# Written places for a kernel's side work and value products, and a wait carried by the custom instruction itself

## The chip, the core and the metric

The kernel runs on one core of a Trainium2 chip. The metric is the device time of one execution in microseconds (us); lower is better.

## What is computed

One transformer block with adaptive layer norm (inputs x of 4 batches x 1024 tokens x 128), cut to what matters here:

```
h = layernorm(x) * (1 + ca) + sa
scores = Q K^T / sqrt(8) + lambda * (tanh(Q) J) tanh(K)^T     # 16 heads of 8, causal
x = x + ga * (softmax(scores) V) Wo^T + ...
h = layernorm(x) * (1 + cb) + sb
x = x + gb * (alpha * expert(h) + (1 - alpha) * h)             # one of 8 experts per token, 128-512-128
```

## The kernel before

The attention part works in 16 groups: 4 batches (b) of 4 groups (g) of 4 heads. The batches have three bodies, "first" (b = 0), "middle" (b = 1 and 2) and "last" (b = 3). A group has 12 units, a unit being 512 (or, on the diagonal, 384, 256 or 128) queries by 128 keys, and each unit has 4 slots, one for a head. So a group is 48 slots, numbered 0 to 47, and group numbers here run from 0 to 15 over the batches.

In a slot TensorE multiplies out one tile of scores into one of three PSUM banks (line 1285, on the diagonal with a masking matmul, line 1289), and ScalarE takes its exponential into SBUF (line 1041). Four slots make a unit, and the value product of a unit (`products`, line 1259) multiplies the four exponentials with the values. A score waits for the exponential three slots before it, an exponential for the value product four units before it.

Softmax needs the row maxima ahead of the scores, so the maxima of a later group are made while a group runs: "items" stand between the score slots. An item of kind "m" is a chunk k of TensorE's maxima matmuls (line 1219, masked by line 1224) into two of four PSUM banks, which VectorE then reduces: chunks with t of 4 or more, of 640 to 1024 columns, by a custom instruction (line 1704, which stands in the trace with a short accumulator read behind it), the others by a plain reduction (line 1711). There are 22 chunks a group. Item "T" turns the maxima (line 1207 on TensorE, 1689 and the lines behind it on VectorE), and SP sends them on (line 442); the first score of the next group waits for that transfer (m_in). Items "P" prepare the next batch (projections), items "R" and VectorE's own steps "D" finish the batch before (output projection, norms, routing).

The order of items is a list (`SEQ` with insertions). The slot behind which TensorE issues each was worked out by `schedule` from `SLOT_COST`, `item_cost` and `LEAD`: items are spread so that the estimated VectorE work keeps pace with the slots. TensorE runs its list strictly in order: where an item's wait for a free bank (max_used) is not met, the scores behind it stand too. VectorE runs the items in the same order, whatever their slots.

The value product of unit u was issued `LAG` = 2 units behind, that is after slot 4u + 11 (a slot of 48 or more lies in the next group), but at the end of a batch all that were left were issued at once. The value products add up in one PSUM bank, which ScalarE empties twice a group (`evacuate`, line 1022): units 0 to 3 behind slot 23, units 4 to 11 behind slot 7 of the next group, or, for a batch's last group, at the batch's end.

When the 16 groups are done (637 us in the profile), the expert part follows: 46 tiles of sorted rows.

## Time and profile before

| what | before |
|---|---|
| time, median of 3 runs | 765.58 us (764.19 to 767.05) |
| the profiled execution: span from first to last instruction | 763.0 us; its own time is not given apart from this, and the median lies 2.6 us above the span |
| TensorE busy | 676.8 us (89%) |
| VectorE busy | 542.5 us (71%) |
| ScalarE busy | 500.7 us (66%) |
| TensorE's granted clock, mean | 0.964 of full speed, and full in all the stretches of groups 1 to 14 |

"Busy" is the time in which an engine has an instruction running. TensorE's ends are modelled and contain the way out of the array, so that its busy share overstates how full it is.

### The profile page before, as it was taken

To read this page: it belongs to the slowest core of one execution; us is meant where nothing else is said; L and a number is where in the kernel's file an instruction comes from. 1 tells how busy PE (TensorE), PEld (TensorE's weight loads), DVE (VectorE), ACT (ScalarE), POOL (GpSimd) and SP (SyncE) were. 2 spreads that over 40 slices of the span, in tenths; PEclk is the share of its full clock that TensorE was granted. 3 is DMA by queue.
4 is the path that set the end of the run, shared out by engine and by line. 5 is a ranking of instruction groups with operands and counts; after the bars stand their busy time and mean duration, and the time that the engine had idled before them with its cause. 6 is when DMAs were issued, how large, how long until landed. Compare 5 with 4: busy or idle time off the path is not lost.

```text
span 763.0 us, 15337 instructions
## 1 busy us (share of the span) xinstructions
PE 676.8 (89%) x5199; PEld 341.9 (45%) x5199; DVE 542.5 (71%) x1248; ACT 500.7 (66%) x1182; POOL 257.0 (34%) x340
## 2 busy tenths in 40 slices
PE   3668899999999998999999989999998989898793
PEld 2244334333333433444334434343443325888793
DVE  6969766887866787777667878778877802797553
ACT  1422577766768876667877676867576788666572
POOL 2006609200201843513129334120261300456643
PEclk9956899999999999999999999999999999999997
DMA  8377542333321250614304324326131463532510
GB/s 223 138 241 258 201 138 70 127 108 105 119 64 64 71 180 10 202 34 162 119 18 132 120 86 128 115 102 168 38 103 44 169 206 107 164 100 77 157 35 11
DMA packets 56213, 89.88 MB, mean 118 GB/s; under 512 B 11025, under 2 KB 26925, under 8 KB 55880
## 3 DMA queue, kind: packets, MB, share of 16 engines
q1 hardware_dynamic: 50484, 79.01, 33.2%
q0 software_dynamic: 3392, 7.90, 2.9%
q10 hardware_dynamic: 2260, 2.00, 0.9%
q8 instruction: 42, 0.69, 0.4%
q14 instruction: 35, 0.29, 0.1%
HBM read 50.07 MB, written 36.86 MB: 114 GB/s over the span
## 4 chain that ended last, share of the span: by engine, by line
PE 53%; DVE 17%; ACT 11%; DMA 6%; issue 6%; SPq 3%; ACTq 1%; POOL 1%; DVEq 0%; POOLq 0%
PE PS L1259 15%; PE PS L1219 12%; PE PS L1285 11%; ACT arenaA L1041 7%; DVE PS L1704 5%; PE PS L1347 3%; DVE block_max L1711 3%; PE PS L1336 3%; ACT arenaB L958 2%; PE PS L1289 2%; SPq L395 2%; DVE arenaB L1382 2%; PE PS L1224 1%; DMA arenaB<-r_den 1%; DVE arenaA L1382 1%
## 5 line engine op out<-in xcount | busy, mean ns | idle before, releaser
L1041 ACT ACTIVATE arenaA<-PS 128x512 f32<-128x512 f32 (+3 forms) x768 | 332.3, 497 | 142.8 <-PE PS L1289 97.1
L1704 DVE CUSTOM_DVE_ANT_0 PS<-PS,mask 128x1024 f32<-128x1024 f32 (+3 forms) x256 | 261.4, 1035 | 87.9 <-PE PS L1219 84.8
L1285 PE MATMUL PS<-arenaA 99*128 99x512 bf16 (+3 forms) x768 | 221.3, 332 | 14.6 <-ACT arenaA L1041 11.6
L1219 PE MATMUL PS<-arenaA 96*128 96x512 bf16 (+3 forms) x768 | 200.1, 337 | 19.8 <-DVE block_max L1711 7.9
L1285 PEld LDWEIGHTS PS<-arenaA 99*128 99x128 bf16 x768 | 71.5, 97 | 202.1 <-ACT arenaA L1041 143.1
L1259 PE MATMUL PS<-arenaA,Vs 128*9 128x512 f32 (+3 forms) x1536 | 158.3, 488 | 0.0
L1711 DVE TENSOR_REDUCE block_max<-PS 128x8 f32<-128x1024 f32 (+1 forms) x96 | 100.3, 1045 | 29.6 <-PE PS L1224 27.8
L1219 PEld LDWEIGHTS PS<-arenaA 96*128 96x128 bf16 x768 | 66.9, 100 | 84.8 <-DVE maxima L1704 28.2
L1289 PE MATMUL PS<-after,identb 128*128 128x128 bf16 x512 | 104.3, 221 | 0.0
L857 POOL DMA_INDIRECT out_dram<-arenaA x46 | 46.8, 1018 | 79.6 <-DVE arenaA L1382 76.7
L1090 ACT ACTIVATE arenaA<-PS,b1p 128x128 f32<-128x128 f32 x184 | 53.0, 375 | 26.1 <-PE PS L1336 26.0
L1336 PE MATMUL PS<-arenaA 128*128 128x128 f32 x368 | 51.4, 284 | 6.5 <-DVE arenaA L1827 6.4
L1347 PE MATMUL PS<-arenaA 128*128 x368 | 50.1, 281 | 1.8 <-issue 1.8
L1289 PEld LDWEIGHTS PS<-after,identb 128*128 128x128 bf16 x512 | 50.5, 99 | 2.3
L1224 PE MATMUL PS<-identb,after 128*128 128x128 bf16 x256 | 50.9, 227 | 0.0
L1336 PEld LDWEIGHTS PS<-arenaA 128*128 128x128 f32 x368 | 46.1, 197 | 9.8 <-DVE arenaA L1827 9.7
L800 POOL DMA_INDIRECT by_expert<-arenaB,slot x24 | 23.6, 982 | 72.1 <-PE PS L1259 72.1
L1259 PEld LDWEIGHTS PS<-arenaA,Vs 128*9 128x9 f32 x1536 | 24.6, 88 | 51.0 <-ACT arenaA L1041 27.0
L1347 PEld LDWEIGHTS PS<-arenaA 128*128 128x128 f32 x368 | 45.9, 196 | 2.3 <-issue 2.3
L669 POOL TENSOR_TENSOR arenaB<-arenaB 128x1024 f32<-128x1024 f32 x12 | 25.6, 2136 | 55.6 <-ACT arenaB L899 55.6
L1704 DVE DVE_READ_ACCUMULATOR2_ANT maxima<- 128x1 f32 x256 | 35.5, 138 | 0.2
L1827 DVE COPY arenaA<-PS 128x128 f32<-128x128 f32 x46 | 12.9, 282 | 29.4 <-PE PS L1327 29.3
(220 smaller groups left out, 686.9 us busy)
## 6 DMA issues: line engine op xcount, KB each, us to landing
arenaA<-k_parts SPq DMA_DIRECT2D x96, 128.0 KB, 2.7
arenaA<-q_parts SPq DMA_DIRECT2D x93, 128.0 KB, 2.6
o_raw<-OT SPq DMA_DIRECT2D x32, 256.0 KB, 2.0
arenaA<-by_expert SPq DMA_DIRECT2D x31, 192.5 KB, 3.1
q_parts<-arenaB SPq DMA_DIRECT2D x18, 256.0 KB, 3.4
k_parts<-arenaB SPq DMA_DIRECT2D x18, 256.0 KB, 4.3
arenaA<-in_L_ffn_W_dram SPq DMA_DIRECT2D x2, 2048.0 KB, 10.7
w_turned<-arenaA SPq DMA_DIRECT2D x2, 2048.0 KB, 6.9
```

The lines of the kernel that those rows point to most:

```text
L857: g.indirect_dma_start(out_rows, bass.IndirectOffsetOnAxis(ap=XSI[n % NX][:, TOKEN:GATE], axis=0), YS[:, n % U, :], None, bounds_check=B * ...
L1041: a.activation(PT[:, u % EB, h, off:HALF], PS[:, 4 + n % SB_, off:HALF], ACT.Exp).then_inc(exp_ok, 1)
L1090: last = a.activation(HR[:, n % 3, k * P:(k + 1) * P], PS[:, 3 + n % 2, k * P:(k + 1) * P], ACT.Relu, bias=b1p[:, bass.ds(expert[n] * FC + ...
L1219: last = mm(PS[:, place + c0 // HALF, at:at + c1 - c0], SQ(g, h)[0:KROWS, t * P:(t + 1) * P], SK(g, h)[0:KROWS, c0:c1], start=(at == 0), s ...
L1224: last = mm(diag, after[:, :], identb[:, :], start=False, stop=True, skip_group_check=True)
L1259: last = mm(PS[32 * h:32 * h + VW, 7, off:HALF], Vs[:, g, (kb * HG + h) * VW:(kb * HG + h + 1) * VW], PT[:, u % EB, h, off:HALF], start=(k ...
L1285: last = mm(bank[:, off:HALF], SK(g, h)[0:MROWS, kb * P:(kb + 1) * P], SQ(g, h)[0:MROWS, qc * HALF + off:(qc + 1) * HALF], start=True, sto ...
L1289: last = mm(bank[:, off:off + P], identb[:, :], after[:, :], start=False, stop=True, skip_group_check=True)
L1336: last = mm(PS[:, 3 + n % 2, k * P:(k + 1) * P], W1C[n % 3][:, k * P:(k + 1) * P], XT[:, n % 3, :], start=(k == 0), stop=True, skip_group_ ...
L1347: last = mm(PS[:, 6 + n % 2, 0:D], HR[:, n % 3, k * P:(k + 1) * P], W2T[:, bass.ds(expert[n] * FF + k * P, P)], start=(k == 0), stop=(k == ...
L1704: v.tensor_tensor_reduce(out=src, in0=src, in1=mask[:, S - n:S], scale=1.0, scalar=-3e38, op0=ALU.add, op1=ALU.max, accum_out=maxima[:, pl ...
L1711: v.tensor_reduce(block_max[:, place % 2, heads[0]:heads[-1] + 1, t, 0:t + 1], src.rearrange("p h (c q) -> p h c q", q=P), AX.X, ALU.max). ...
```

## The change

Three things are edited. The planner's costs are taken out, and `PLACES` gives the slot of each item of each group by number; the order of the items is the same. `VALUES_AT` gives the slot behind which each unit's value product is issued, counted from the group's first slot (values of 48 and more lie in the next group, now also across a batch's end, and the emptying of a batch's last half moves to slot 7 of the next batch). On VectorE the semaphore increment `dve.sem_inc(dve_turn, 1)` that stood between the wait for a chunk and the custom instruction is gone: in the built program the wait was carried by that increment, an instruction of its own, and is now carried by the custom instruction. VectorE's program has 255 such instructions fewer; nothing waits for `dve_turn`. The sigmoid of ScalarE has a written unit as well. The diff, its tables cut to the lines that are spoken of:

```diff
-                cost = [item_cost(g, m, kind, k, prep) for m, (kind, _, k) in enumerate(seq)]
-                early = 0.82 if last and g == NG - 2 else 1.0
-                pace = early * (sum(SLOT_COST) + sum(c[1] for c in cost)) / max(1, sum(c[0] for c in cost))
...
+                places, slots = list(PLACES[body][g]), []
+                for kind, _, k in seq:
+                    slots.append(places.pop(0) if kind != "D" else slots[-1] if slots else 0)
...
+            middle=(
...
+                (1, 5, 7, 9, 13, 13, 16, 19, 21, 24, 25, 27, 28, 31, 34, 36, 36, 39, 40, 42, 43, 46, 46, 47, 47),
+                (1, 2, 3, 4, 6, 7, 8, 10, 14, 16, 18, 20, 22, 22, 24, 26, 28, 29, 32, 32, 36, 39, 42, 42, 47, 47),
...
+            last=(
+                (6, 9, 10, 16, 17, 21, 24, 24, 26, 26, 28, 30, 30, 33, 34, 35, 36, 38, 38, 39, 40, 43, 44, 44, 47),
...
+        VALUES_AT = dict(
...
+            middle=(
...
+                (10, 19, 23, 23, 28, 35, 39, 43, 43, 51, 55, 55)),
...
-                        trail.append((g, u))
-                        if len(trail) > LAG:
-                            products(b, *trail.pop(0))
-                for g, u in trail:
-                    products(b, g, u)
+                            for unit in due.pop(gi * NU * HG + n, ()):
+                                products(*unit)
...
-                        if u == LAG - 1 and g:
-                            evacuate(b, g - 1, 1)
+                        if u == LAG - 1 and b * NG + g:
+                            before = b * NG + g - 1
+                            evacuate(before // NG, before % NG, 1)
                 if body == "last":
                     begin_tiles()
-                evacuate(b, NG - 1, 1)
+                    evacuate(b, NG - 1, 1)
...
                 if t >= 4:
                     h = heads[0]
-                    dve.sem_inc(dve_turn, 1)
+
                     src = src.rearrange("p a q -> p (a q)")[:, 0:n]
                     v.tensor_tensor_reduce(out=src, in0=src, in1=mask[:, S - n:S], scale=1.0, scalar=-3e38, op0=ALU.add, op1=ALU.max,
```

The slots of some items before and now (k is the chunk; group numbers count over all batches):

| groups | item: slot before > now |
|---|---|
| 1 to 3 | k6: 2, 2, 2 > 0, 0, 2; k13: 18, 17, 17 > 14, 14, 15; k21: 34, 35, 35 > 29, 31, 33 |
| 5, 9 | k6: 2 > 1; k10: 9 > 13; k14: 18 > 21; T: 40 > 43 |
| 6, 10 | k6: 2 > 1; k9: 7 > 4; k11: 12 > 7; k13: 18 > 10; k14: 19 > 14; T: 39, unchanged |
| 7, 11 | k7: 4 > 3; k11: 14 > 9; k13: 19 > 14; k21: 34 > 33 |
| 12 | k6: 2 > 6; k9: 6 > 16; k11: 11 > 21; k12: 17 > 24; k21: 32 > 35 |
| 14 | k6: 2 > 1; k13: 18 > 14; T: 35 > 38 |

What stands on TensorE, at three places. In the rows line 1285 (now 1304) is a score, 1289 (now 1308) its mask, 1219 (now 1233) a chunk, 1224 (now 1238) its mask, 1259 (now 1273) a value product, with four matmuls for a unit. First the end of batch 2 and the beginning of batch 3 (groups 11 and 12) before:

```order
L1219 MATMUL PS<-arenaA 128x512
L1224 MATMUL PS<-identb,after 128x128
L1219 MATMUL PS<-arenaA 128x512
L1224 MATMUL PS<-identb,after 128x128
L1259 MATMUL PS<-arenaA,Vs 9x384 x4
L1259 MATMUL PS<-arenaA,Vs 9x256 x4
L1259 MATMUL PS<-arenaA,Vs 9x128 x4
L1285 MATMUL PS<-arenaA 128x512
L1289 MATMUL PS<-after,identb 128x128
L1285 MATMUL PS<-arenaA 128x512
L1289 MATMUL PS<-after,identb 128x128
```

and now:

```order
L1233 MATMUL PS<-arenaA 128x512
L1238 MATMUL PS<-identb,after 128x128
L1233 MATMUL PS<-arenaA 128x512
L1238 MATMUL PS<-identb,after 128x128
L1304 MATMUL PS<-arenaA 128x128
L1308 MATMUL PS<-after,identb 128x128
L1304 MATMUL PS<-arenaA 128x512
L1308 MATMUL PS<-after,identb 128x128
L1304 MATMUL PS<-arenaA 128x512
L1308 MATMUL PS<-after,identb 128x128
L1304 MATMUL PS<-arenaA 128x512
L1308 MATMUL PS<-after,identb 128x128
```

Before, two chunks and twelve value matmuls stood between the last score of group 11 (masked by 128x128) and the first of group 12 (128x512); now nothing does.

Second, the beginning of group 6, the third group of a middle batch, before:

```order
L1259 MATMUL PS<-arenaA,Vs 9x384 x4
L1285 MATMUL PS<-arenaA 128x512
L1289 MATMUL PS<-after,identb 128x128
L1285 MATMUL PS<-arenaA 128x512
L1289 MATMUL PS<-after,identb 128x128
L1285 MATMUL PS<-arenaA 128x512
L1289 MATMUL PS<-after,identb 128x128
L1219 MATMUL PS<-arenaA 128x512
L1219 MATMUL PS<-arenaA 128x128
L1285 MATMUL PS<-arenaA 128x512
L1289 MATMUL PS<-after,identb 128x128
L1259 MATMUL PS<-arenaA,Vs 9x256 x4
```

and now:

```order
L1304 MATMUL PS<-arenaA 128x512
L1308 MATMUL PS<-after,identb 128x128
L1304 MATMUL PS<-arenaA 128x512
L1308 MATMUL PS<-after,identb 128x128
L1233 MATMUL PS<-arenaA 128x512
L1233 MATMUL PS<-arenaA 128x128
L1304 MATMUL PS<-arenaA 128x512
L1308 MATMUL PS<-after,identb 128x128
L1233 MATMUL PS<-arenaA 128x384
L1238 MATMUL PS<-identb,after 128x128
L1233 MATMUL PS<-arenaA 128x384
L1238 MATMUL PS<-identb,after 128x128
```

Before, one chunk (k6) stood among the first four scores, and value products ahead of and behind them; now two chunks (k6 and k7) stand there, the third follows, and the value products have moved on.

Third, group 12 from its fourth score on, before:

```order
L1285 MATMUL PS<-arenaA 128x512
L1289 MATMUL PS<-after,identb 128x128
L1219 MATMUL PS<-arenaA 128x512
L1219 MATMUL PS<-arenaA 128x128
L1285 MATMUL PS<-arenaA 128x512
L1289 MATMUL PS<-after,identb 128x128
L1219 MATMUL PS<-arenaA 128x384
L1224 MATMUL PS<-identb,after 128x128
L1219 MATMUL PS<-arenaA 128x384
L1224 MATMUL PS<-identb,after 128x128
```

and now from its fourth score's mask on:

```order
L1304 MATMUL PS<-arenaA 128x512
L1308 MATMUL PS<-after,identb 128x128
L1273 MATMUL PS<-arenaA,Vs 9x384 x4
L1304 MATMUL PS<-arenaA 128x384
L1308 MATMUL PS<-after,identb 128x128
L1304 MATMUL PS<-arenaA 128x384
L1308 MATMUL PS<-after,identb 128x128
L1304 MATMUL PS<-arenaA 128x384
L1308 MATMUL PS<-after,identb 128x128
L1233 MATMUL PS<-arenaA 128x512
L1233 MATMUL PS<-arenaA 128x128
L1304 MATMUL PS<-arenaA 128x384
```

Before, chunk k6 (512 and 128 columns) and chunk k7 (the two of 384) stood behind the third and fourth scores; now k6 stands behind the seventh, and k7 is not yet there.

## Rows read from the trace of the kernel before

**Rows 1.** The page's head, and busy time by engine.
```profile
span 763.0 us, 15337 instructions
PE 676.8 (89%) x5199; PEld 341.9 (45%) x5199; DVE 542.5 (71%) x1248; ACT 500.7 (66%) x1182; POOL 257.0 (34%) x340
```
**Rows 2.** Chain that ended last, share of the span by engine and by line.
```profile
PE 53%; DVE 17%; ACT 11%; DMA 6%; issue 6%; SPq 3%; ACTq 1%; POOL 1%; DVEq 0%; POOLq 0%
PE PS L1259 15%; PE PS L1219 12%; PE PS L1285 11%; ACT arenaA L1041 7%; DVE PS L1704 5%; PE PS L1347 3%; DVE block_max L1711 3%; PE PS L1336 3%; ACT arenaB L958 2%; PE PS L1289 2%; SPq L395 2%; DVE arenaB L1382 2%; PE PS L1224 1%; DMA arenaB<-r_den 1%; DVE arenaA L1382 1%
```
**Rows 3.** Waits: who for whom, us in total, times, longest.
```profile
DVE PS L1704 <- PE PS L1219: 84.8, 109, 4.2
PEld PS L1219 <- DVE maxima L1704: 28.2, 58, 1.1
```
**Rows 4.** Busy us by engine in groups 1, 4, 5, 6, 7, 12, 14, and behind them.
```profile
core 0: us, PE busy (x) PEld busy (x) DVE busy (x) ACT busy (x) POOL busy (x), PEclk, DMA share, GB/s
125.40:155.70 30.30, 29.82 (x253) 12.32 (x250) 24.23 (x44) 21.57 (x50) 13.29 (x7) 1.00 0.30 98
219.90:261.90 42.00, 39.60 (x273) 16.30 (x270) 26.63 (x52) 35.04 (x72) 13.60 (x7) 1.00 0.24 69
261.90:296.30 34.40, 32.37 (x268) 13.78 (x264) 28.58 (x55) 21.76 (x50) 17.76 (x29) 1.00 0.38 126
296.30:332.40 36.10, 33.43 (x277) 14.72 (x273) 27.68 (x60) 25.48 (x61) 15.72 (x28) 1.00 0.37 112
332.40:365.50 33.10, 31.13 (x284) 12.89 (x280) 25.29 (x50) 23.99 (x58) 7.93 (x8) 1.00 0.36 117
510.80:544.40 33.60, 31.61 (x253) 13.90 (x249) 28.08 (x55) 21.29 (x50) 1.78 (x9) 1.00 0.37 104
580.10:612.10 32.00, 29.07 (x246) 10.89 (x242) 24.89 (x61) 23.87 (x58) 7.81 (x8) 1.00 0.42 139
637.20:763.00 125.80, 102.11 (x862) 96.35 (x854) 76.68 (x291) 76.83 (x233) 60.76 (x64) 0.94 0.34 99
```
**Rows 5.** The same in the first and the later part of groups 5 and 6.
```profile
261.90:273.00 11.10, 10.91 (x99) 5.06 (x96) 8.24 (x14) 7.78 (x20) 10.87 (x6) 1.00 0.49 156
273.00:296.30 23.30, 21.47 (x171) 8.72 (x168) 20.34 (x42) 13.98 (x31) 6.89 (x24) 1.00 0.32 111
296.30:307.10 10.80, 9.10 (x84) 3.79 (x80) 6.55 (x10) 9.10 (x25) 3.90 (x2) 1.00 0.15 48
307.10:332.40 25.30, 24.33 (x197) 10.94 (x193) 21.14 (x51) 16.38 (x36) 11.81 (x27) 1.00 0.46 139
```
**Rows 6.** Timeline: start us, us, engine, line, operation; idle before it and releaser.
```profile
485.50 0.22 PE L1224 MATMUL PS<-identb,after 128*128 128x128 bf16 x1
485.76 1.23 DVE L1711 TENSOR_REDUCE block_max<-PS 128x8 f32<-128x1024 f32 x1 [1.36 <-PE PS L1224]
...
496.35 0.60 PE L1219 MATMUL PS<-arenaA 96*128 96x512 bf16 x2
...
497.13 1.23 DVE L1704 CUSTOM_DVE_ANT_0 PS<-PS,mask 128x1024 f32<-128x1024 f32 x1 [0.50 <-PE PS L1219]
```
**Rows 7.** Timeline at the end of group 11: SP, TensorE and ScalarE.
```profile
505.58 0.78 SPq L442 DMA_DIRECT2D arenaA<-mrow  x1
...
509.40 1.48 PE L1259 MATMUL PS<-arenaA,Vs 128*9 128x384 f32 x24
510.82 0.39 PE L1285 MATMUL PS<-arenaA 99*128 99x512 bf16 x1
510.95 0.60 ACT L1022 ACTIVATE OT<-PS 128x512 f32<-128x512 f32 x1 [2.66 <-PE PS L1259]
```
**Rows 8.** Timeline at the end of group 6: the turned maxima and the next score.
```profile
329.00 0.78 SPq L442 DMA_DIRECT2D arenaA<-mrow  x1
...
332.39 0.10 PEld L1285 LDWEIGHTS PS<-arenaA 99*128 99x128 bf16 x1 [0.65 <-DMA arenaA<-mrow]
```
**Rows 9.** VectorE in group 12: chunk k12 and its last chunk.
```profile
520.34 1.10 DVE L1704 CUSTOM_DVE_ANT_0 PS<-PS,mask 128x896 f32<-128x896 f32 x1 [1.46 <-PE PS L1219]
...
543.74 1.22 DVE L1711 TENSOR_REDUCE block_max<-PS 128x8 f32<-128x1024 f32 x1
```

More of the change, by code:

```diff
@@ L225, in build @@
                 [("m", 1, 0), ("m", 1, 1), ("T", 0, 0)] + [("m", 1, k) for k in range(2, EARLY)]
-        SLOT_COST = [70 * (kb >= 4 * qc) + (HALF - max(0, kb - 4 * qc) * P) * 0.87 for qc, kb in UNITS for h in range(HG)]
         POST = ("O0", "O1", "H0", "H1", "S", "C")
-        LEAD = -1400
         NEWTON = 3
@@ L247, in build, with schedule @@
         STATS_AT = {2: ((13, "D", ("stats_b", 2)),), 3: ((13, "D", ("stats_b", 3)),)}
-        D_COST = {("stats_b", b_): 1600 for b_ in (2, 3)} | dict(denominators=870, attended=1090, stats_x0=800, stats_x1=800, norm_x0=800, norm_x1=800, scale_h=1090,
-                      shift_h=1090, stats_h0=800, stats_h1=800, norm_h0=800, norm_h1=800, weigh=80)
-        R_COST = dict(O0=(580, 872), O1=(580, 872), H0=(250, 548), H1=(250, 548), S=(130, 640), C=(300, 500))
-        P_COST = dict(X=(250, 548), Q=(250, 858), K=(250, 858), V=(770, 872), J=(250, 858))
-        def item_cost(g, n, kind, k, prep):
-            dve, pe_ = (D_COST.get(k, 110), 0) if kind == "D" else R_COST[k] if kind == "R" else P_COST[PREP[k][0]] if kind == "P" else \
-                (1000, 213) if kind == "T" else (150 + chunk_cols(k) * 1.04 + (180 if CHUNKS[k][1] >= 4 else 0) + (250 if k == NM - 1 else 0),
-                               chunk_cols(k) * 0.42 + (len(CHUNKS[k][0]) * 65 if CHUNKS[k][1] < 4 else 0))
-            return dve, pe_
-        BEST_IN = dict(middle=2, last=1)
-        def schedule(prep, post, last):
+        SIGMOID_IN = dict(middle=(2, 9), last=(1, 9))
+        PLACES = dict(
+            first=(
[4 rows of a table added]
+            middle=(
[4 rows of a table added]
+            last=(
[3 rows of a table added]
+                ()))
+        VALUES_AT = dict(
+            first=(
[4 rows of a table added]
+            middle=(
[4 rows of a table added]
+            last=(
[4 rows of a table added]
+        def schedule(body, prep, post, last):
             groups, n = [], 0
@@ L272, in schedule @@
                 seq = [it for it in seq if not last or g + it[1] < NG]
-                cost = [item_cost(g, m, kind, k, prep) for m, (kind, _, k) in enumerate(seq)]
-                early = 0.82 if last and g == NG - 2 else 1.0
-                pace = early * (sum(SLOT_COST) + sum(c[1] for c in cost)) / max(1, sum(c[0] for c in cost))
-                slots, clock, m = [], 0, 0
-                for i in range(NU * HG):
-                    clock += SLOT_COST[i]
-                    while m < len(seq) and (sum(c[0] for c in cost[:m]) * pace <= clock + LEAD or i == NU * HG - 1):
-                        clock += cost[m][1]
-                        slots.append(i)
-                        m += 1
+                places, slots = list(PLACES[body][g]), []
+                for kind, _, k in seq:
+                    slots.append(places.pop(0) if kind != "D" else slots[-1] if slots else 0)
+                assert not places and slots == sorted(slots)
                 items = []
@@ L289, in schedule @@
             return groups, n
-        BODIES = dict(first=schedule(True, STATS_AT, False), middle=schedule(True, POST_AT, False), last=schedule(False, POST_LAST, True))
+        BODIES = dict(first=schedule("first", True, STATS_AT, False), middle=schedule("middle", True, POST_AT, False), last=schedule("last", False, POST_LAST, True))
         N0 = len(FIRST)
@@ L1266, in _ @@
             pe.wait_ge(mod_ok, 1)
+            due = {}
+            for gi in range(B * NG):
+                body = "first" if gi < NG else "middle" if gi < (B - 1) * NG else "last"
+                for u in range(NU):
+                    due.setdefault(gi * NU * HG + VALUES_AT[body][gi % NG][u], []).append((gi // NG, gi % NG, u))
             def attention(b, body):
-                trail = []
                 for g in range(NG):
@@ L1303, in _ @@
             attention(B - 1, "last")
+            for at in sorted(due):
+                for unit in due[at]:
+                    products(*unit)
             def tail(k):
```

3 lines of the change are left out of this document (1 added, 2 removed), and 19 rows, old and new, of tables (first, last, middle).

## The prediction

> **What bounds the kernel now.** I read the page's head first [rows 1], then the chain that ended last [rows 2], the waits [rows 3], and the busy time of each engine group by group [rows 4]. The reader is to see that no engine is full. TensorE has 89% and VectorE 71%, yet the chain is made of TensorE (53%), VectorE (17%) and ScalarE (11%): the end is passed from one engine to another. The stretch behind 637 us, 125.8 us long, contains nothing that the change touches; all that can be won or lost lies in the 16 groups.
>
> In those groups VectorE's share is the number to look at, since the chunks of maxima are its work, and the items set when it gets them. It is busy 24.23 of 30.30 us in group 1 (80%), 28.58 of 34.40 in group 5 (83%), 28.08 of 33.60 in group 12 (84%), but only 27.68 of 36.10 in group 6 (77%), 25.29 of 33.10 in group 7 (76%) and 24.89 of 32.00 in group 14 (78%) [rows 4]. Groups 9, 10 and 11 repeat 5, 6 and 7 within 0.3 us. Group 6 shows why: in its first 10.8 us VectorE is busy 6.55 us (61%), where ScalarE (9.10 us) has norms to do beside the exponentials, and in the other 25.3 us it is busy 21.14 (84%) [rows 5]. It is short of work early, and full later. Groups 4 and 8 are another matter: ScalarE is busy 35.04 of 42.00 us there and TensorE 39.60, VectorE only 26.63 (63%), and I expect nothing from the order of VectorE's items.
>
> **The increment.** The plain reduction, which carries its own wait, started 0.04 us behind the end of the matmul that released it (485.50 + 0.22 against 485.76). The custom instruction behind the increment started 0.18 us behind the end of its matmul (496.35 + 0.60 against 497.13) [rows 6]. So 0.14 us a time can go, wherever VectorE waited for TensorE. That happened 109 times of 256 [rows 3], so the upper bound is 109 x 0.14 = 15 us. Where VectorE comes late to a chunk, the increment has long been done and lies under the instruction before it: nothing goes. On the chain the custom instructions hold 5% of 763 us, 38 us [rows 2]; at about 1.04 us each that is 37, and if 109 of 256 of them waited, 16 x 0.14 = 2.2 us. I take 2.2, with 0 and 15 as ends.
>
> The Trainium skill speaks against this term ("VectorE: DVE Perf Modes", The DRAIN you can't avoid): eight copies took the same time with a semaphore behind each as with one at the end, the semaphore costing nothing extra. By it the sum below would be 2.2 us higher. There the signal hangs on the copy; here it is an instruction of its own in front, and the two starts above differ, so the row decides.
>
> **The batches' ends.** Between the last score of group 11 and the first of group 12 stood 24 value matmuls, 1.48 us, and ScalarE had nothing for 2.66 us [rows 7]. Now none stands there. What is late next is the transfer of the turned maxima: at the end of group 6 the first score was released by it 3.39 us after its issue (329.00 to 332.39) [rows 8]. At the end of group 11 it was issued at 505.58, so it had landed by about 509.0, 1.8 us ahead of the first score at 510.82. So the 1.48 us can go in full there. But the products still have to be done, among the next group's scores, where they hold up others. I take 1.0 us at each of three ends, 3.0 in all, between 0 and 4.4. ScalarE's emptying of the last half, and the store and reload behind it, come 8 slots later in groups 4, 8 and 12; VectorE's reciprocal that waits for the reload stands at slot 21 of all three now, which I hold for late enough.
>
> **Earlier items.** In groups 6 and 10 the chunks k6 to k14 move up by 1 to 8 slots, so VectorE gets work in the part in which it had 61%. If its share over the group becomes 82%, as in groups 5 and 12, group 6 takes 27.68 / 0.82 = 33.8 us, 2.3 less; for two groups 4.6. In 7 and 11 the items move up by up to 5 slots, and at group 1's 80% they take 25.29 / 0.80 = 31.6, 1.5 less each, 3.0. Group 14 at 80% takes 31.1, 0.9 less. Groups 1 to 3 I leave as they are. Sum 8.5. The ends: nothing, where the chunk is early but its bank isn't free; and the best share seen (84%) in every group from 1 to 14 but 4 and 8, which gives 1.3 in group 1 and, taken alike, in 2 and 3, 0.2 in each of 5 and 9, 3.0 in 6 and 10 and, taken alike, in 13, 2.8 in 7 and 11, and 2.2 in 14: 21 us.
>
> **Later items.** In groups 5 and 9 they move down by 2 to 4 slots, though VectorE is at 74% early (8.24 of 11.10) and 87% afterwards (20.34 of 23.30) [rows 5], so what is lost early can hardly be made good. A slot is 34.40 / 48 = 0.72 us; four slots are 2.9 us, none is the other end; I take 1.0 a group, 2.0. In group 12 they move down by 4 to 10 slots. Chunk k12 started at 520.34, 9.5 us behind the group's start, and VectorE's last chunk ended at 544.96 [rows 9]. With k11 now at slot 21, k12 can't start before slot 24 has come. At the group's mean slot of 0.70 us that is 16.8 us behind the start, 7.3 late; but with hardly a chunk among them the scores go faster, and at ScalarE's rate (50 activations in 21.29 us of busy time [rows 4]; 24 of them 10.2 us) and a reciprocal of about a microsecond ahead of it, k12 comes 11 to 12 us behind the start, 2 late. I take 2.0, between 0 and 7.3. The moved turn of the maxima (T, slot 40 to 43 in groups 5 and 9) brings the wait of [rows 8] into play at two more ends; it is inside the same 1.0.
>
> **The sum.** 2.2 + 3.0 + 8.5 - 2.0 - 2.0 = 9.7 us less. The profiled execution has a span of 763.0 us [rows 1], the median of the runs is 2.6 above it; I subtract from the median and leave the 2.6: 765.6 - 9.7 = 755.9 us, span 753.3.
>
> **The rivals.**
>
> *TensorE's own work sets the pace.* It is busy 94% of group 5 and 93% of group 6 [rows 4], and of the chain 53% is its own. Then the order of the items moves idle time about and only the increment is won: 765.6 - 2.2 = 763.4 us, within 0.5% of before. Against it speaks that group 1 has 98% with the same modelled ends, so that the busy share isn't yet at its limit.
>
> *The increment is free*, as the skill's rule has it. In this kernel it would be hidden behind the matmul's end that VectorE waits for; then 758.1 us, and the starts of the custom instructions would stay 0.18 us behind their matmuls. The starts in [rows 6] speak against it.
>
> *Early chunks block TensorE.* A chunk whose banks aren't free stands at the head of TensorE's list, and the next scores behind it, and ScalarE runs dry. Before, this took 28.2 us in 58 waits for a custom instruction, 0.49 us each [rows 3]. In group 6 the eight chunks k6 to k13 now stand within slots 1 to 10, about 10 x 0.75 = 7.5 us, and are some 8 x 1.1 = 8.8 us of VectorE's time, so the last must wait about 1.3 us. Some 150 chunks have moved up (22 in each of groups 1 to 3, 6, 7, 10, 11). If n of them wait 0.49 us more each on the chain, the time is 755.9 + 0.49 n: the 765.6 of before at n = 20, slower by more than 0.5% from n = 28, about one in five, 774 us at one in four and 780 at one in three. Against it: k6 to k10 come when VectorE had been idle.
>
> *All groups become alike.* With the 21 us above, the 4.4 of the ends and no price of the later items, 765.6 - 2.2 - 4.4 - 21 = 738; halfway between this and the forecast it is 747.
>
> **Chances and range.** Forecast (750 to 761, the likeliest one's own range) 0.50; increment free (758) 0.08; all alike (738 to 750) 0.13; TensorE's pace (761.8 to 767) 0.17; blocking (767 to 780) 0.12. About 0.5%, 3.8 us, is what a measurement of this kernel can tell from no change, so "faster" means below 761.8 and "slower" above 769.4. Faster is 0.50 + 0.08 + 0.13 = 0.71; slower 0.11; same 0.18. The range from 744 to 768 leaves out about half of "all alike" and nearly all of "blocking", 0.18.
>
> **What the changed profile would show.** Increment: custom instructions start 0.04 us behind the matmul they wait for, not 0.18, and VectorE's total of such waits falls from 84.8. Ends: no value matmuls between a batch's last and first scores, and ScalarE's wait of 2.66 us there shorter. Earlier items: groups 6 and 10 near 33.8 us, 7 and 11 near 31.6, with VectorE's share at 80% or more, and above 70% in the first 11 us of group 6. Later items: groups 5 and 9 longer by about 1 us and 12 by about 2. Wrong would make it: groups 6 and 7 as long as before with more waits of TensorE for VectorE (blocking), or with VectorE idle elsewhere (TensorE's pace); and group 12 longer by 5 us or more.

## The result: 728.0 us against 766.3, far more than forecast

The changed kernel took 728.01 us (median of 4 runs, 726.86 to 732.6), the kernel before 766.32 us beside it (4 runs, 764.19 to 767.15). The ratio is 0.951, with an interval of 0.946 to 0.955. The forecast was 755.9 with a range of 744 to 768: the direction was right, the gain four times as large as said, and the range didn't hold it.

The page of the changed kernel, its head, busy times and chain, to be read against [rows 1, 2]. A score is L1304 now (L1285 before), its mask L1308 (L1289), a chunk L1233 and L1238 (L1219, L1224), a value product L1273 (L1259), an exponential L1054 (L1041), the custom instruction L1723 (L1704):

```profile
span 725.1 us, 15082 instructions
PE 652.2 (90%) x5199; PEld 347.9 (48%) x5199; DVE 541.5 (75%) x1248; ACT 497.1 (69%) x1182; POOL 256.6 (35%) x340
PE 58%; DVE 13%; DMA 8%; POOL 7%; ACT 4%; issue 4%; SPq 4%; ACTq 1%; DVEq 0%; POOLq 0%
PE PS L1304 15%; PE PS L1273 14%; PE PS L1233 12%; PE PS L1366 3%; PE PS L1355 3%; DVE PS L1723 3%; PE PS L1308 3%; DMA arenaB<-r_den 3%; ACT arenaA L1054 2%; DMA q_parts<-arenaB 2%; DVE arenaB L1401 2%; PE PS L1170 2%; POOL arenaA L712 1%; SPq L409 1%; POOL arenaA L704 1%
```

The work is the same (VectorE 541.5 us against 542.5, ScalarE 497.1 against 500.7). The chain now leans on TensorE (58%, 53% before) and less on ScalarE (4%, 11% before). The waits of the changed kernel, against [rows 3] (who waits for whom, us, times, longest):

```profile
DVE PS L1723 <- PE PS L1233: 71.9, 92, 4.3
PEld PS L1233 <- DVE maxima L1723: 20.5, 47, 1.1
PEld PS L1304 <- ACT arenaA L1054: 107.4, 196, 1.7
ACT OT L1035 <- PE PS L1273: 0.7, 2, 0.5
```

The last two had these rows before; the last is ScalarE's emptying of a finished half of the value sums, which waits for that half's last product:

```profile
PEld PS L1285 <- ACT arenaA L1041: 143.1, 265, 1.3
ACT OT L1022 <- PE PS L1259: 10.4, 11, 2.7
```

TensorE waits less for ScalarE (143.1 to 107.4 us), less for VectorE (28.2 to 20.5), and ScalarE hardly waits for products any more. Groups 1, 4, 5, 6, 7, 12, 14 and the stretch behind the groups, against [rows 4], in the same columns:

```profile
124.30:152.70 28.40, 28.40 (x253) 12.97 (x250) 24.27 (x44) 21.07 (x50) 13.25 (x7) 1.00 0.33 106
208.60:248.30 39.70, 39.01 (x303) 17.67 (x302) 26.86 (x53) 34.37 (x72) 11.39 (x6) 1.00 0.22 65
248.30:282.00 33.70, 30.33 (x250) 13.91 (x248) 29.33 (x57) 21.65 (x51) 19.95 (x30) 1.00 0.42 139
282.00:314.20 32.20, 31.95 (x273) 15.26 (x274) 27.52 (x59) 25.13 (x61) 15.70 (x28) 1.00 0.41 125
314.20:343.90 29.70, 29.40 (x266) 13.07 (x265) 24.51 (x50) 23.86 (x57) 7.45 (x8) 1.00 0.37 122
480.40:515.50 35.10, 32.54 (x276) 14.61 (x274) 28.34 (x57) 21.88 (x51) 1.63 (x7) 1.00 0.38 108
548.30:576.40 28.10, 27.55 (x244) 11.57 (x242) 23.73 (x56) 23.53 (x58) 7.34 (x9) 1.00 0.45 144
600.40:725.10 124.70, 99.17 (x850) 93.46 (x846) 77.81 (x291) 76.60 (x233) 60.38 (x64) 0.96 0.34 99
```

The stretch behind the groups is 1.1 us shorter than before (124.7 us), the one ahead of them 1.1 too (81.8 us, 82.9 before); the rest of the gain lies in the groups, in nearly all of them. From first score to first score (group 15 to the end of its last exponential), in us:

| group | 0 | 1 | 2 | 3 | 4 | 5 | 6 | 7 | 8 | 9 | 10 | 11 | 12 | 13 | 14 | 15 | sum |
|---|---|---|---|---|---|---|---|---|---|---|---|---|---|---|---|---|---|
| before | 42.5 | 30.3 | 31.8 | 32.4 | 42.0 | 34.4 | 36.1 | 33.2 | 42.0 | 34.1 | 36.1 | 33.2 | 33.6 | 35.7 | 32.1 | 25.1 | 554.4 |
| after | 42.4 | 28.4 | 27.8 | 28.1 | 39.7 | 33.8 | 32.2 | 29.8 | 39.5 | 35.1 | 32.2 | 29.7 | 35.1 | 32.8 | 28.2 | 24.0 | 518.6 |

In group 1 TensorE is busy 28.40 of 28.40 us. That is the thing to look into: how far above its own shortest time did TensorE stand, before and after? I worked this out from the starts of its matmuls. For each kind and size, the time from one matmul's start to the next's has a shortest value that most of them show (219 ns from a 512-column score or chunk to another of its kind). The sum of these over all matmuls is TensorE's **shortest time**; what the starts lie apart beyond it are its **waits**. In the groups, before: 467 us and 88. After: 460 and 58. In groups 1 to 3 the waits fell from 1.4, 2.9 and 2.9 us to 0.6, 0.5 and 0.5. So TensorE waits some 29 us less, and its shortest time itself fell by 7 us.

The second has a plain cause in the starts. From a 512-column score to another it is 219 ns, to a value matmul behind it 309 ns; from the last value matmul of 512 columns to a further one it is 410 ns, to a score 525 ns. So each **change over** from scores and chunks to value products and back costs 0.09 + 0.115 = 0.2 us. In groups 1 to 14 TensorE changed over 162 times before and 129 times after, since the written places put two units' products behind the same score 37 times, and four units' once. The changed kernel, TensorE in group 2 (the four value matmuls of a unit stand as x8 in the trace):

```profile
161.28 0.59 PE L1304 MATMUL PS<-arenaA 99*128 99x512 bf16 x2
161.81 0.83 PE L1273 MATMUL PS<-arenaA,Vs 128*9 128x384 f32 x8
162.57 0.82 PE L1304 MATMUL PS<-arenaA 99*128 99x512 bf16 x3
163.23 0.49 PE L1233 MATMUL PS<-arenaA 96*128 96x512 bf16 x2
163.65 0.84 PE L1273 MATMUL PS<-arenaA,Vs 128*9 128x256 f32 x16
164.42 0.39 PE L1304 MATMUL PS<-arenaA 99*128 99x512 bf16 x1
```

The product of 384 columns takes 162.57 - 161.81 = 0.76 us to the next score; those of 256 and 128 columns together (x16) take 164.42 - 163.65 = 0.77.

The increment went as the starts of [rows 6] said. VectorE in group 12 now, behind a chunk's two matmuls:

```profile
483.34 0.43 PE L1233 MATMUL PS<-arenaA 96*128 96x512 bf16 x2
483.82 0.83 DVE L1723 CUSTOM_DVE_ANT_0 PS<-PS,mask 128x640 f32<-128x640 f32 x1 [2.04 <-PE PS L1233]
```

It starts 0.05 us behind the matmul's end, not 0.18; over all the custom instructions that waited, the median is 38 ns behind 92 matmuls now, and was 190 ns behind 109.

### The profile page after: what moved, and what is told of

It reads as the page before. It is cut to its first block, busy times and chain, and to the rows that moved or that the text cites. A ratio compares the mean times of both kernels' runs of the same rounds, so it can differ in the third digit from the quotient of the medians.

```text
span 725.1 us, 15082 instructions
## 1 busy us (share of the span) xinstructions
PE 652.2 (90%) x5199; PEld 347.9 (48%) x5199; DVE 541.5 (75%) x1248; ACT 497.1 (69%) x1182; POOL 256.6 (35%) x340
## 4 chain that ended last, share of the span: by engine, by line
PE 58%; DVE 13%; DMA 8%; POOL 7%; ACT 4%; issue 4%; SPq 4%; ACTq 1%; DVEq 0%; POOLq 0%
PE PS L1304 15%; PE PS L1273 14%; PE PS L1233 12%; PE PS L1366 3%; PE PS L1355 3%; DVE PS L1723 3%; PE PS L1308 3%; DMA arenaB<-r_den 3%; ACT arenaA L1054 2%; DMA q_parts<-arenaB 2%; DVE arenaB L1401 2%; PE PS L1170 2%; POOL arenaA L712 1%; SPq L409 1%; POOL arenaA L704 1%
## 5 line engine op out<-in xcount | busy, mean ns | idle before, releaser
L1054 ACT ACTIVATE arenaA<-PS 128x512 f32<-128x512 f32 (+3 forms) x768 | 329.9, 497 | 120.9 <-PE PS L1308 79.8
L1723 DVE CUSTOM_DVE_ANT_0 PS<-PS,mask 128x1024 f32<-128x1024 f32 (+3 forms) x256 | 260.6, 1037 | 74.0 <-PE PS L1233 71.9
L1304 PE MATMUL PS<-arenaA 99*128 99x512 bf16 (+3 forms) x768 | 215.6, 331 | 2.6 <-ACT arenaA L1054 1.0
L1233 PE MATMUL PS<-arenaA 96*128 96x512 bf16 (+3 forms) x768 | 194.9, 336 | 12.0 <-DVE block_max L1730 3.6
L1273 PE MATMUL PS<-arenaA,Vs 128*9 128x512 f32 (+3 forms) x1536 | 153.3, 490 | 1.1 <-ACT OT L1035 0.7
L1304 PEld LDWEIGHTS PS<-arenaA 99*128 99x128 bf16 x768 | 72.6, 98 | 165.3 <-ACT arenaA L1054 107.4
L1308 PE MATMUL PS<-after,identb 128*128 128x128 bf16 x512 | 104.7, 221 | 0.0
L1233 PEld LDWEIGHTS PS<-arenaA 96*128 96x128 bf16 x768 | 67.8, 100 | 71.2 <-DVE maxima L1723 20.5
L1273 PEld LDWEIGHTS PS<-arenaA,Vs 128*9 128x9 f32 x1536 | 28.5, 89 | 51.9 <-issue 26.1
L1308 PEld LDWEIGHTS PS<-after,identb 128*128 128x128 bf16 x512 | 50.5, 99 | 4.0 <-issue 0.7
L1238 PE MATMUL PS<-identb,after 128*128 128x128 bf16 x256 | 50.7, 226 | 0.0
L1355 PEld LDWEIGHTS PS<-arenaA 128*128 128x128 f32 x368 | 44.6, 191 | 10.9 <-DVE arenaA L1846 10.7
L1366 PEld LDWEIGHTS PS<-arenaA 128*128 128x128 f32 x368 | 44.7, 192 | 2.2 <-issue 2.1
L1723 DVE DVE_READ_ACCUMULATOR2_ANT maxima<- 128x1 f32 x256 | 35.6, 139 | 0.2
```

Of the source, the lines that this page charges most:

```text
L1054: a.activation(PT[:, u % EB, h, off:HALF], PS[:, 4 + n % SB_, off:HALF], ACT.Exp).then_inc(exp_ok, 1)
L1233: last = mm(PS[:, place + c0 // HALF, at:at + c1 - c0], SQ(g, h)[0:KROWS, t * P:(t + 1) * P], SK(g, h)[0:KROWS, c0:c1], start=(at == 0), s ...
L1238: last = mm(diag, after[:, :], identb[:, :], start=False, stop=True, skip_group_check=True)
L1273: last = mm(PS[32 * h:32 * h + VW, 7, off:HALF], Vs[:, g, (kb * HG + h) * VW:(kb * HG + h + 1) * VW], PT[:, u % EB, h, off:HALF], start=(k ...
L1304: last = mm(bank[:, off:HALF], SK(g, h)[0:MROWS, kb * P:(kb + 1) * P], SQ(g, h)[0:MROWS, qc * HALF + off:(qc + 1) * HALF], start=True, sto ...
L1308: last = mm(bank[:, off:off + P], identb[:, :], after[:, :], start=False, stop=True, skip_group_check=True)
```

## The experiments

For each run: its median, its ratio to the kernel before in the same runs, and from its profiled execution TensorE's changes over (groups 1 to 14), shortest time and waits (groups 0 to 15, us).

| run | median | ratio, interval | changes | shortest | waits |
|---|---|---|---|---|---|
| before | 766.3 | 1 | 162 | 467 | 88 |
| after | 728.0 | 0.951, 0.946 to 0.955 | 129 | 460 | 58 |
| e1 increment out, alone | 761.2 | 0.994, 0.992 to 0.996 | 162 | 467 | 84 |
| e2 after, increment back | 734.5 | 0.960, 0.958 to 0.962 | 129 | 460 | 65 |
| e3 written items alone | 766.9 | 1.001, 0.999 to 1.002 | 162 | 467 | 91 |
| e4 written products alone | 766.9 | 1.002, 1.001 to 1.004 | 129 | 461 | 100 |
| e5 before, products apart from items | 764.4 | 0.998, 0.997 to 1.000 | 169 | 469 | 86 |
| e6 after, products onto items | 755.6 | 0.988, 0.982 to 0.993 | 167 | 468 | 75 |
| e7 carried products alone | 766.3 | 1.001, 1.000 to 1.003 | 168 | 468 | 87 |
| e8 after, products apart from items | 762.6 | 0.996, 0.994 to 0.999 | 168 | 469 | 84 |
| e9 after, items of 5 and 9 back | 736.1 | 0.958, 0.953 to 0.963 | 129 | 460 | 66 |
| e10 after, pairs split | 735.3 | 0.960, 0.957 to 0.963 | 165 | 468 | 53 |
| e11 after, products a slot later | 745.1 | 0.974, 0.970 to 0.977 | 130 | 461 | 73 |
| e12 before, products in pairs | 790.1 | 1.032, 1.029 to 1.035 | 84 | 447 | 131 |
| e13 after, four pairs split | 728.1 | 0.950, 0.947 to 0.954 | 133 | 461 | 58 |
| e14 after, one pair a slot later | 734.1 | 0.957, 0.953 to 0.962 | 129 | 460 | 64 |
| e15 after, products a slot earlier | 770.2 | 1.005, 1.003 to 1.007 | 129 | 461 | 97 |

**The granted clock.** One thing moves these profiles beside the edits. In groups 1 to 14 of the kernel before TensorE's granted clock was full (2.4 GHz); in the changed kernel's profile it fell to half (1.2 GHz) once, in group 9. Groups 5 and 9 have the same instructions, and in both TensorE waited 2.9 us for a bank that VectorE still held. Behind that wait the clock stayed full in group 5 and was at half in group 9:

```profile
266.29 1.16 PE L1181 MATMUL PS<-WOG,arenaB 128*128 128x128 f32 x8 [2.90 <-DVE maxima L1723]
401.42 2.08 PE L1181 MATMUL PS<-WOG,arenaB 128*128 128x128 f32 x8 [2.92 <-DVE maxima L1723]
266.20:269.60 3.40, 3.31 (x23) 2.50 (x24) 3.19 (x9) 1.90 (x4) 0.00 (x0) 1.00 0.85 287
401.30:404.70 3.40, 3.28 (x12) 2.42 (x13) 2.27 (x7) 0.60 (x1) 0.00 (x0) 0.50 0.84 271
```

Group 5 took 33.75 us, group 9 35.10: the fall cost 1.35 us. The profiles of e1, e6, e7, e10 and e11 have no such fall in groups 1 to 14, those of e5 and e8 one, the others two or more. The table counts what a fall costs among the waits.

**Each part by itself.** e1 takes only the increment out of the kernel before; e2 puts it back into the changed one.

```diff
                     h = heads[0]
-                    dve.sem_inc(dve_turn, 1)
                     src = src.rearrange("p a q -> p (a q)")[:, 0:n]
```

> The kernel before, with the semaphore increment in front of the custom instruction taken out and nothing else. As predicted (an increment costs 0.14 us only where VectorE waits on the chain): 763 us, 2 to 3 less than before. Rival, the increment sits in every round between TensorE and VectorE: 109 waits of 0.14 us all count, about 751. Rival, it is free: 766.

> The changed kernel with the increment put back, so written places and value products alone. As predicted: 730 us, 2 above the changed kernel. If the removal is what lets the written places work (VectorE is fuller there): 735 or more. If the increment is free: 728.

Alone it gave 4.6 us; beside the tables 6.5. Part of the 6.5 may be the clock: in e2's profile it fell in groups 5 and 6 too, which are 1.6 and 1.7 us longer than in the changed kernel, against 0.5 in group 10 at full clock. The tables are worth 31 us with the increment in place.

e3 keeps the changed kernel's items, with the increment, and goes back to products two units behind, emptied at a batch's end; e4 keeps its products and goes back to the planner's items.

```diff
-                            for unit in due.pop(gi * NU * HG + n, ()):
-                                products(*unit)
+                        trail.append((g, u))
+                        if len(trail) > LAG:
+                            products(b, *trail.pop(0))
```

> The kernel before with the written places of the items alone: value products two units behind and all at a batch's end, increment kept. Theory, the gain is that items no longer heap up behind slot 47, where they hold up the next group's first scores (ScalarE's gaps between groups sum to 34 us before and 12 us after): most of it is here, 738 to 745, with the gaps short except at the three batches' ends. Rival, the written value products do it: 755 to 762 here.

> The kernel before with the written value products alone, carried over a batch's end: planner's items, increment kept. Theory of the heaps: the heaps behind slot 47 stay, so 757 to 763, the gain mostly at the three batches' ends. Rival, the value products do it: 738 to 748.

In all, neither gave anything: 766.9 both. Two parts that sum to nothing by themselves and give 31 us together: adding their prices cannot give that. By groups each gave and took. In e3 groups 6, 7, 10, 11 and 14 got 8.1 us shorter together, and 5, 9 and 12 8.7 longer, with a fall of the clock in 5 and 9 (a mean of 0.95 over the group). In e4 groups 2, 3, 5, 7, 9, 11 and 14 got about 1 to 1.5 us shorter each, and 4, 8 and 12 2.2 to 4.8 longer (0.96 in 12). TensorE's times fit: e4 has the shorter one (461) and 100 us of waits, e3 the old one and 91. The profiled execution of e4 took 774.8 us, 7.9 above its median, so that its 100 is likely more than in most executions.

**Do items and products collide?** In e5 and e6 a rule places the products: in e5, with the planner's items and the increment, at the nearest place without an item, one to a place; in e6, with the changed kernel's items, at the nearest place with one. e8 is the changed kernel with the rule of e5.

```diff
+                    window = range(gi * NU * HG + 4 * u + 8, gi * NU * HG + 4 * u + 16)
+                    last = min((v for v in window if v > last and v not in busy), key=lambda v: abs(v - at), default=max(at, last))
```

> The kernel before (planner's items, increment kept) with one rule more: each value product goes to the slot nearest to its old one that has no item, between 8 and 15 slots behind its unit's first, one product a slot, carried over a batch's end. No slot has both (before: 85, changed: 48). Theory of the meeting: ScalarE runs dry where TensorE has an item and a product between two scores (71 us of ScalarE's idle time before, 28 in the changed kernel), so separating them takes 20 to 35 us off: 731 to 746. Rival, the two tables win by fitting each other and the waits in detail: 755 to 766.

> The changed kernel, with each value product moved to the nearest slot that has an item, in the same window: 175 slots with both, where it had 48. Theory of the meeting: 127 more meetings at some 0.5 us of ScalarE's idle time each, 760 or more. Rival, fit in detail with meetings of no account: 730 to 745.

> The changed kernel's written items, no increment, with the value products by the rule of the first kernel of this call: nearest slot without an item. Theory of the meeting: as fast as the changed kernel or faster, 715 to 730, since the 48 meetings left are gone. Rival, the written value products are worth more than the absence of meetings: 735 to 750.

The theory fell. With no place that holds both (e5, e8) nearly nothing is won, and with 175 such places (e6) the kernel is faster than with none (e8, the same items; e6 starts from the written places and e8 from the old ones, so the two differ in more than this). Keeping products off the items is not enough to win what the written places win.

**The batches' ends.** e7 is the kernel before with products at the places they had, but carried over the batches' ends, and the emptying with them.

```diff
-                    due.setdefault(gi * NU * HG + VALUES_AT[body][gi % NG][u], []).append((gi // NG, gi % NG, u))
+                    due.setdefault(gi * NU * HG + 4 * u + 11, []).append((gi // NG, gi % NG, u))
```

> The kernel before with value products by the old rule (slot 4u + 11), but carried over a batch's end like the others, with the emptying of the bank. As predicted for the batches' ends: 3 us less, 762 to 763. Rival, the later emptying delays the denominators of groups 4, 8 and 12: 766 or more.

Nothing: 766.3 us. Groups 3, 7 and 11 got 0.65 us shorter each, but groups 4 and 8 got 0.36 longer and group 12 1.8. ScalarE's waits for products fell from 10.4 us to 2.4, those for scores grew.

**The price of a change over.** e10 takes the changed kernel's pairs apart by one slot, as in the third group of the first batch:

```diff
-                (10, 19, 22, 22, 26, 29, 29, 32, 37, 43, 55, 55),
+                (10, 19, 21, 22, 26, 28, 29, 32, 37, 43, 54, 55),
```

> The changed kernel, with each of the 37 pairs of value products apart by one slot; nothing moves by more than one slot but a few products at the end of group 1. In the changed kernel a value matmul starts 309 ns behind the start of a 512-column score instead of the 219 ns at which the next score starts, and a score starts 525 ns behind the last value matmul of 512 columns where the next value matmul starts 410 ns behind it: a change to the products and back costs TensorE 0.2 us. Theory of the price of the change over: some 35 changes more, so TensorE's shortest time for the work rises by about 7 us and the time to about 735 us. Theory that an interruption costs ScalarE's 0.45 us each: about 744 us. Theory that pairs have no part in it: 727 to 730 us.

e12 is e7 with the products of two units together, at the place of the second.

```diff
-                    due.setdefault(gi * NU * HG + 4 * u + 11, []).append((gi // NG, gi % NG, u))
+                    due.setdefault(gi * NU * HG + 4 * (u | 1) + 11, []).append((gi // NG, gi % NG, u))
```

> The planner's items and the increment of before, with the value products of units 0 and 1, 2 and 3 and so on issued together, at the place of the second, and carried over the batches' ends. With single products carried over, 766.3 us was measured. Theory of the price of the change over: about half the changes (168 to about 90 in groups 1 to 14) at 0.2 us, so 16 us less, 750 us. Theory of the fit: every second unit now has no product and every other one two, TensorE runs ahead in the one and ScalarE waits in the other, so TensorE's waits in front of scores grow from 22 us and the time stays at 762 to 772 us.

e10 took 7.2 us more. TensorE in group 2 of e10, at the place shown above:

```profile
164.81 0.62 PE L1273 MATMUL PS<-arenaA,Vs 128*9 128x256 f32 x8
165.36 0.39 PE L1304 MATMUL PS<-arenaA 99*128 99x512 bf16 x1
165.59 0.49 PE L1233 MATMUL PS<-arenaA 96*128 96x512 bf16 x2
166.01 0.41 PE L1273 MATMUL PS<-arenaA,Vs 128*9 128x128 f32 x8
166.34 0.39 PE L1304 MATMUL PS<-arenaA 99*128 99x512 bf16 x1
```

Single, the two products take 0.55 + 0.33 = 0.88 us to the next score, where the pair took 0.77, and one more 0.09 ahead of it: 0.2 us. Groups 1 and 2, with 4 and 3 changes more, got 1.1 us longer each. Over groups 1 to 14 the shortest time rose by 7.5 us; only 4.4 of it shows in their length, mostly because group 9 got 1.7 shorter: its clock was 0.95 in the changed kernel's profile and 1.00 in e10's. The other 13 groups, at full clock in both, got 6.2 us longer together. The stretches ahead of and behind the groups differ by up to 3 us between profiles of kernels that are alike there. So the pairs are worth some 6 to 7 us.

But e12, with half the changes and a shortest time 20 us below that of before, is the slowest of all. Its waits (the exponentials for scores, the custom instructions for chunks, the chunks for custom instructions; 97.1, 84.8 and 28.2 us before):

```profile
ACT arenaA L1057 <- PE PS L1311: 122.7, 82, 5.9
DVE PS L1726 <- PE PS L1236: 105.0, 95, 4.3
PEld PS L1236 <- DVE maxima L1726: 49.1, 88, 1.3
```

With two products in every second unit and none in the others, TensorE waits 131 us instead of 88. Fewer changes are worth something only where the products still stand so that TensorE needn't wait.

**How exact must the places be?** e11 puts the changed kernel's products one slot later wherever the unit four behind allows it, e15 one slot earlier, e14 one single pair later; pairs stay pairs.

```diff
-                (10, 19, 23, 23, 28, 35, 39, 43, 43, 51, 55, 55)),
+                (11, 19, 23, 23, 29, 35, 39, 43, 43, 51, 55, 55)),
```

> The changed kernel, with value products one slot later wherever the unit four behind still finds its place free (the pairs stay pairs, and no product moves by more than one slot). Theory of the price of the change over: as many changes, so 728 us, 727 to 730. Theory of the fit: TensorE's waits in front of scores (5.2 us in groups 1 to 14 of the changed kernel, 23.2 before) come back in part, and the time is between 735 and 750 us.

> The changed kernel, with value products one slot earlier wherever their exponentials have long been issued (pairs stay pairs, no product moves by more than one slot). One slot later cost 17 us. Theory that later is what is bad (the unit four behind waits for its place): one slot earlier is no worse than the changed kernel, 725 to 730 us. Theory of the fit: 64 places instead of 48 hold both an item and a product, the waits come back as they did one slot later, and the time is 738 to 750 us.

One slot later costs 17 us, one slot earlier 42, at the same number of changes. Later is not what is bad; being off the places is. e14 shows how a single place does this (groups 4 and 8):

```diff
-                (11, 16, 22, 22, 24, 31, 35, 40, 41, 46, 46, 51),
+                (11, 16, 23, 23, 24, 31, 35, 40, 41, 46, 46, 51),
```

> The changed kernel, with one pair of value products of groups 4 and 8 alone (units 2 and 3) one slot on, from slot 22, which has no item, to slot 23, which has two. With all products one slot on, the exponential of slot 24 came 2.31 us behind that of slot 23 instead of 1.25. Theory that the place counts by what else stands between the same two scores: groups 4 and 8 get 0.8 to 1.1 us longer each, 40.5 to 40.8 and 40.3 to 40.6, and the time is about 730 us. Theory that only the table as a whole counts (one product is made good within a few slots): both stay within 0.3 us of 39.7 and 39.5.

Groups 4 and 8 took 41.05 and 40.81 us instead of 39.71 and 39.47: 1.34 us more, both. The exponential of slot 24 came 1.06 us later, that of slot 25 1.34, and every one from there to the group's end 1.34. First the changed kernel (ScalarE and TensorE around slot 24 of group 4), then e14:

```profile
222.69 0.40 PE L1273 MATMUL PS<-arenaA,Vs 128*9 128x128 f32 x8
223.02 0.39 PE L1304 MATMUL PS<-arenaA 99*128 99x512 bf16 x1
224.18 0.61 ACT L1035 ACTIVATE OT<-PS 128x512 f32<-128x512 f32 x1
224.96 0.60 ACT L1054 ACTIVATE arenaA<-PS 128x512 f32<-128x512 f32 x1 [0.17 <-PE PS L1304]
```

```profile
224.11 0.84 PE L1273 MATMUL PS<-arenaA,Vs 128*9 128x256 f32 x16
224.88 0.39 PE L1304 MATMUL PS<-arenaA 99*128 99x512 bf16 x1
225.02 0.60 ACT L1035 ACTIVATE OT<-PS 128x512 f32<-128x512 f32 x1 [1.23 <-PE PS L1273]
225.51 0.59 ACT L1054 ACTIVATE arenaA<-PS 128x512 f32<-128x512 f32 x1
225.76 1.04 PE L1273 MATMUL PS<-arenaA,Vs 128*9 128x512 f32 x8 [0.49 <-ACT OT L1035]
```

The pair is the last of its half. One slot later it stands behind two items, the emptying behind it waits 1.23 us, the exponential comes behind the emptying, and the first product of the next half waits 0.49 us for it. Nothing later in the group gives it back: what stood there was full (in the changed kernel TensorE is busy 23.30 of 23.30 us from 225.0 to the group's end). e15 shows the other side, products that come ahead of the emptying:

```profile
PE PS L1273 <- ACT OT L1035: 8.7, 17, 1.6
```

The changed kernel has 0.7 us of that. Groups 5 and 9 were 1.4 us longer each as well. That is the clock, not the pair's place: it was 0.95 and 0.91 there, 1.00 and 0.95 in the changed kernel, one fall more in each. Group 5 took 35.2 us at 0.95 in e13 too, where groups 4 and 8 are as in the changed kernel. So of e14's 6.1 us the pair's place explains 2.7; whether it brings on the falls is not shown.

**Can it be bettered?** e9 gives groups 5 and 9 the planner's items again, e13 splits their two pairs.

```diff
-                (10, 15, 22, 22, 26, 35, 39, 43, 46, 51, 55, 55),
+                (10, 15, 21, 22, 26, 35, 39, 43, 46, 51, 54, 55),
```

> The changed kernel, with the items of groups 5 and 9 alone at the places that the planner of before gave them. The written value products stay. Theory of the fit (the waits go only where items and products were placed with each other): the two groups get longer than the 33.75 and 35.10 us of the changed kernel, and the time goes above 730 us. Theory that the items of these groups were moved too late: with the planner's items beside the written products they took 32.98 and 32.62 us (run with the value products alone), so 0.8 and 2.5 us less, and the time is about 724.7 us. No effect beyond these two groups and the ones behind them is expected.

> The changed kernel, with the two pairs of value products of groups 5 and 9 apart by one slot (units 2 and 10 one slot earlier). With every pair apart these two groups took 33.52 and 33.38 us, in the changed kernel 33.75 and 35.10. Theory that what counts is the place against the items of the same group: 33.5 and 33.4 again, so about 1.9 us less in all, 726 us. Theory that each place counts against the whole table: the gain does not come alone, and the two groups stay at 33.7 to 35.1, 728 us.

Neither did. In e9 these groups took 38.3 and 37.2 us instead of 33.8 and 35.1, but at a clock of 0.91 and 0.95 instead of 1.00 and 0.95. Only group 9 compares like with like: 2.1 us longer. Groups 6 and 10, whose places are as in the changed kernel, took 1.7 us more each at 0.95, so a good part of e9's 8.1 us is the clock; the one of its four executions with a mean clock of 0.966 (the others 0.951 to 0.956) took 729.4 us. In e13 the two groups took 35.2 and 35.1, both at 0.95, and the time is that of the changed kernel. What no run tried is to take away the wait of 2.9 us in these groups, behind which the clock fell.

## Why the prediction was wrong, step by step

**What bounds the kernel.** This is the step that failed. I took VectorE's share as the number to look at, made the items' term from it, and gave none to the products' places inside the groups. For the items alone it came near. e3 has the same items, the increment and the old products; its groups 6 and 7, against [rows 4]:

```profile
299.00:333.00 34.00, 33.00 (x276) 14.94 (x272) 26.36 (x60) 25.35 (x61) 15.69 (x28) 1.00 0.39 119
333.00:365.10 32.10, 31.21 (x284) 12.99 (x280) 25.41 (x50) 24.03 (x58) 7.91 (x8) 1.00 0.37 121
```

They took 34.1 and 32.1 us (33.8 and 31.6 forecast), and with 10, 11 and 14 that is 8.1 us less, where 8.5 was forecast. But groups 5, 9 and 12, whose items stand later, took it back, and e3 as a whole gained nothing. The 31 us came when the products were written too (e2). VectorE's share then rose past the 84% that was the best seen before [rows 4]: 27.52 of 32.20 us in group 6 (85%), 24.27 of 28.40 in group 1 (85%). In groups 1 to 3 of the changed kernel TensorE is the bound: it stands 0.5 to 0.6 us above its shortest time.

**What was left out.** I priced the products' new places at the batches' ends alone, as a nuisance among the next group's scores. All 192 products have a written place, and the 37 pairs were in the diff. Without the products' places the written items gain nothing in all (e3), nor do the products' places without the items (e4), and the pairs are worth some 6 to 7 us of their own. Groups 1 to 3, "left as they are", got 1.9, 4.0 and 4.4 us shorter, and 4 and 8, of which I expected nothing, 2.3 and 2.5. That "faster" came out right was luck in good part: of the terms in the sum, the increment alone gave a gain by itself; the ends (e7) and the items in all (e3) gave none. The two pairs of starts (309 against 219 ns, 525 against 410) were in the trace of before.

**The increment, -2.2.** The mechanism was right, the size wrong: 4.6 us alone, 6.5 beside the tables. I scaled its upper bound by the share that the custom instructions have on the chain, which was too small a share; the bounds held. By the Trainium skill ("VectorE: DVE Perf Modes", The DRAIN you can't avoid) a semaphore costs nothing extra on a copy; the rival built on it, an increment that costs nothing, falls with e1 (0.994, 0.992 to 0.996). On that page a semaphore follows each copy; here the increment is an instruction of its own ahead of the work.

**The batches' ends, -3.0.** Nothing (e7). At the end of group 11 ScalarE's 2.66 us of [rows 7] did go: the gap between the last exponential of group 11 and the first of group 12 is nil. The transfer of the turned maxima was no obstacle, as said. But the products had to be done in the next group, and there they took the gain back, which I had put at 0.5 us an end.

**Earlier items, -8.5.** Groups 6 and 10 took 32.2 us (forecast 33.8), 7 and 11 29.7 (31.6), 14 28.2 (31.1). Group 6 by its two parts, against [rows 5]:

```profile
282.00:292.80 10.80, 10.78 (x96) 5.16 (x96) 9.67 (x16) 9.31 (x26) 3.90 (x2) 1.00 0.16 49
292.80:314.20 21.40, 21.18 (x179) 10.10 (x178) 17.85 (x44) 15.82 (x36) 11.80 (x27) 1.00 0.54 164
```

VectorE has 9.67 us in the first 10.8 instead of 6.55, so the early chunks did fill its gap, as the step said. With the old products that was worth about the 8.5 us forecast (8.1 in e3); what these groups gained beyond it came with the products.

**Later items, +4.** Beside the old products the sign was right and the size too small: in e3 groups 5, 9 and 12 got 2.7, 3.3 and 2.7 us longer (the clock fell once in 5 and in 9). Beside the written products it is otherwise. In the changed kernel group 12 got 1.5 us longer (forecast 2.0) and 9 1.0 (1.0), 5 0.7 shorter; that 9 agrees is luck, as its 1.0 holds a fall of the clock and group 5, the same instructions, has none. With the planner's earlier places group 9 is 2.1 us longer at the same clock (e9). So a place has no price apart from where the products stand. In group 12 of the changed kernel chunk k12, behind the reciprocal, starts 13.2 us behind the group's first score (9.5 before [rows 9], 11 to 12 forecast):

```profile
493.60 1.07 DVE L1723 CUSTOM_DVE_ANT_0 PS<-PS,mask 128x896 f32<-128x896 f32 x1
```

**The rivals.** "TensorE's own work sets the pace" named the right engine and drew the wrong end from it: its busy share hid both the waits inside (88 us) and the price of the changes. "Early chunks block TensorE" didn't come: its waits for custom instructions fell from 28.2 us to 20.5. "All groups become alike" (738) came nearest, and it rested on VectorE's share too.

**The sum of what was shown.** Of 38 us: 6.5 the increment (some of it perhaps the clock), 6 to 7 the pairs, and the other 25 or so are mostly waits that go only when items and products stand as both tables have them; about 2 us lie ahead of and behind the groups. e11, e14 and e15 show that it is won place by place. What stays open is a rule that would find such places: "apart from items", "in pairs" and "one slot on" were each tried and each failed.

## What to carry to other kernels

Where three engines pass work on through three banks, ask first how far the busiest engine stands above the sum of its own shortest start-to-start times; the busy share doesn't tell. Don't price two tables of places one by one and add: run each alone and both together, and read them group by group, since here they gave 0, 0 and 31 us and each 0 was a sum of gains and losses. Compare groups at the same granted clock. And count how often TensorE goes from one kind of matmul to another and back, as well as how many matmuls there are.

## What the runs showed of the hardware

- Going from bf16 scores to the value matmuls (f32, 9 columns wide) and back cost TensorE 0.09 + 0.115 us beyond the matmuls' own pace, 0.2 us each time; 36 such changes more cost 7.5 us of TensorE's shortest time (e10).
- An increment of a semaphore as VectorE's own instruction between a wait and the work put the start of the work 190 ns behind the matmul's end instead of 38: 4.6 to 6.5 us for some 100 waits.
- Behind the same wait of TensorE, 2.9 us, its granted clock stayed full in group 5 and fell to half (1.2 of 2.4 GHz) in group 9 of one execution; the fall cost 1.35 us.
- One pair of products one slot later cost 1.34 us, and the group kept every bit of it to its end (e14).
